# Older token's shares on ScalarE, reciprocal deviations for two tiles at a time, final norm at a round's end

**Profile.** The page is one execution under the profiler, slowest core; times in us unless marked ns, Lnnn a source line. Parts: engine busy times, 40 slices in busy tenths (PEclk is TensorE's granted clock), DMA queues, the critical chain, the costliest instruction groups (busy, mean ns, idle before and its releaser), DMA issues.

```text
span 2544.8 us, 37583 instructions; the slowest of 8 cores (2516.3 to 2544.8 us)
## 1 busy us (share of the span) xinstructions
PE 2025.0 (80%) x13456; PEld 868.9 (34%) x13456; DVE 1606.5 (63%) x2826; ACT 1066.9 (42%) x1197; POOL 1231.1 (48%) x1316
## 2 busy tenths in 40 slices
PE   3618797987979798898979788797988969798846
PEld 1203242433424243343424234342433324243322
DVE  1416666666766667676676667666666756677555
ACT  2311453625434362535534253443624245363632
POOL 0425527254472726446283635627264552826344
PEclk8759898998989899898989999898998989999978
DMA  9894455564556566455557655555665555565331
GB/s 238 295 300 120 126 154 147 159 166 120 133 161 167 138 160 177 114 147 149 152 151 197 141 128 145 137 152 148 158 177 126 142 130 159 141 154 161 94 90 58
DMA packets 302755, 388.97 MB, mean 153 GB/s; under 512 B 215792, under 2 KB 215920, under 8 KB 298992
## 3 DMA queue, kind: packets, MB, share of 16 engines
q1 hardware_dynamic: 280976, 307.91, 46.6%
q10 hardware_dynamic: 21600, 78.65, 10.5%
HBM read 292.11 MB, written 44.04 MB: 132 GB/s over the span
## 4 chain that ended last, share of the span: by engine, by line
PE 38%; POOL 28%; DMA 13%; DVE 10%; ACT 6%; issue 4%; SPq 2%; POOLq 0%; DVEq 0%; ACTq 0%
PE pj L557 9%; POOL oa L1129 9%; DMA h2T<-ht 8%; PE pj L581 6%; POOL yb L1118 6%; PE pj L625 5%; POOL kT L1111 4%; PE av L536 4%; POOL small L1098 3%; ACT P L968 3%; PE pj L604 3%; POOL small L1097 3%; DVE small L720 2%; DVE small L721 2%; PE sA L456 2%
## 5 line engine op out<-in xcount | busy, mean ns | idle before, releaser
L1097 POOL TENSOR_SCALAR small<-small 128x1 f32<-128x1 f32 x256 | 103.3, 404 | 892.4 <-DVE small L722 884.3
L1129 POOL TENSOR_SCALAR oa<-h2T,small 128x512 f32<-128x512 bf16 x256 | 416.1, 1641 | 87.5 <-DMA h2T<-ht 79.4
L557 PE MATMUL pj<-xk,ring 128*128 128x512 bf16 x1024 | 271.7, 409 | 219.2 <-DVE xk L847 219.2
L968 ACT ACTIVATE P<-sA,small 128x1024 bf16<-128x1024 f32 (+2 forms) x304 | 311.2, 1024 | 250.7 <-PE sA L518 171.0
L968 ACT ACTIVATE P<-sB,small 128x1024 bf16<-128x1024 f32 (+1 forms) x304 | 324.4, 1067 | 206.7 <-PE sB L518 156.4
L490 PE MATMUL sA<-hfm,ring 128*128 128x512 bf16 x960 | 227.3, 392 | 66.2 <-DVE P L772 66.2
L581 PE MATMUL pj<-ring,xr 128*128 128x512 bf16 x1024 | 257.3, 384 | 25.5 <-DVE xr L847 24.9
L536 PE MATMUL av<-vx,P 128*128 128x65 bf16 x4480 | 185.9, 197 | 99.0 <-DVE P L798 98.9
L798 DVE TENSOR_TENSOR P<-P,tri 128x1536 bf16<-128x1536 bf16 (+3 forms) x256 | 162.2, 634 | 158.7 <-ACT P L968 158.7
L604 PE MATMUL pj<-res,kact 128*128 128x512 bf16 x1024 | 249.5, 379 | 0.0
L1111 POOL TENSOR_TENSOR qT<-P 128x512 bf16<-128x512 f32 x128 | 159.9, 1271 | 172.1 <-DVE P L772 172.1
(11 more groups left out here) (78 smaller groups left out, 2989.5 us busy)
## 6 DMA issues: line engine op xcount, KB each, us to landing
xs<-x SPq DMA_DIRECT2D x126, 512.0 KB, 4.8
ring<-wk_bf ACTq DMA_DIRECT2D x90, 512.0 KB, 6.4
ring<-wr_bf SPq DMA_DIRECT2D x64, 512.0 KB, 5.2
out<-yb SPq DMA_DIRECT2D x64, 512.0 KB, 4.8
ring<-wk_bf SPq DMA_DIRECT2D x34, 512.0 KB, 4.7
ring<-wv_bf SPq DMA_DIRECT2D x30, 512.0 KB, 6.7
ring<-wq_bf SPq DMA_DIRECT2D x30, 512.0 KB, 6.0
ring<-wq_bf ACTq DMA_DIRECT2D x30, 512.0 KB, 6.5
```

The lines of the kernel that those rows point to most:

```text
L557: m = e.matmul(pj[dk % 2][:, :], t[:, o:o + 128], xk[:, BS * ci:BS * (ci + 1)], start=ci == 0, stop=ci == 7)
L968: e.activation(out=view(buf, BS * s + qlo, [[2560, 2], [1, BS - qlo]]), in_=view(sS[i % 2], qlo, [[BS, 2], [1, BS - qlo]]), func=AF.Exp, s ...
L1097: e.tensor_scalar(mv[:, 1:2], mv[:, 1:2], eps, None, ALU.add)._wait_ge(v_mv[k], n_t(b, j)).then_inc(g_ve[k], 1)
L1129: i = e.tensor_scalar(um[m % 4], h2T[:, PITCH * c + 15:PITCH * c + 527], om[:, c:c + 1], None, ALU.mult)
```

**Old kernel.**

- median of 3 runs: 2556.97 us (2549.52 to 2558.08)
- profiled execution, its own time: 2546.37 us
- its span, slowest core (4): 2544.8 us
- spans of all cores: 2516.3 to 2544.8 us
- granted TensorE clock, all cores: 0.918 to 0.925 of full speed
- TensorE busy (PE): 2025.0 us, 80%
- VectorE (DVE): 1606.5 us, 63%
- GpSimd (POOL): 1231.1 us, 48%
- ScalarE (ACT): 1066.9 us, 42%
- chain that ended last, by engine: PE 38%, POOL 28%, DMA 13%, DVE 10%, ACT 6%
- `older` (L1129, POOL): 416.1 us in 256, 9% of the chain
- k projection (L557, PE): 271.7 us busy, 219.2 us idle ahead of it, released by the mix

**Reference program.**

```python
def layer(x):                                   # x: 32 x 2048 x 1024, float32
    x = x + layernorm(attn(layernorm(x)))
    return x + layernorm(ffn(layernorm(x)))
def attn(h):                                    # 16 heads of 64, banded: 512 back, blocks of 512
    q, k, v = rope(h @ Wq.T + bq), rope(h @ Wk.T + bk), h @ Wv.T + bv
    return softmax(mask(q @ k.T / 8)) @ v @ Wo.T + bo
def ffn(h):
    prev = shift_by_one_token(h)
    xr, xk = mu_r * h + (1 - mu_r) * prev, mu_k * h + (1 - mu_k) * prev
    return sigmoid(xr @ W_r.T) * (square(relu(xk @ W_k.T)) @ W_v.T)
```

**Change tried.** Three things change. `older` moves from GpSimd's program to ScalarE's: its first four ahead of round 0, the others behind the evictions of rounds 0 to 2. For the norms `w` and `y`, `rstd_pair` takes two tiles in one addition and one power, and stands ahead of the rotary sums of the later column groups. The final norm of a tile stands at the end of its round on ScalarE, its residual sum at the start of the next round on VectorE, and the stores of tiles 1 to 3 behind the rounds, with a semaphore each. Some weight loads and `put_h2(it, 0)` change their place in the order.

```diff
 def use points:
-            use("wq", it + 1, p, at(it, "q%d" % p))
-            use("wk", it + 1, p, at(it, "k%d" % p))
+            use("wq", it + 1, p, at(it, "q%d" % p) if p < 3 else at(it + 1, "r0"))
+            use("wk", it + 1, p, at(it, "k%d" % p) if p < 3 else at(it + 1, "r0"))
 program_sync:
-                if fin and r >= 6:
-                    put_out(it - 1, r - 6)
+                if fin and r == 7:
+                    put_out(it - 1, 0)
...
-                put_out(it - 1, 2)
-                put_out(it - 1, 3)
+                for tj in range(1, 4):
+                    put_out(it - 1, tj)
...
-                put_h2(it, 0)
             load_cs(it + 1, 3)
             if att:
-                for tj in range(1, 4):
+                for tj in range(4):
                     put_h2(it, tj)
 program_vector:
+                        if r >= 6:
+                            final(b, r - 6)
                         gate(b, 2 * r - 8)
...
                         stats_f(b, r - 4)
-                        if r > 4:
-                            final(b, r - 5)
...
+                final(b, 2)
                 final(b, 3)
 program_scalar:
+        def older(b, m):
+            c, om = m % 8, (omk, omr)[m // 8]
+            if m == 0:
+                e.wait_ge(d_hx[0], n_two(b, 2))
+                e.wait_ge(d_hx[1], n_two(b, 3))
...
+            i = e.activation(out=um[m % 4], in_=h2T[:, PITCH * c + 15:PITCH * c + 527], func=AF.Identity,
+                             scale=om[:, c:c + 1])
+            if m >= 4:
+                i._wait_ge(v_mix, n_mix(b, m) - 4)
+            i.then_inc(a_u, 1)
...
                     exp(it, r, 2)
-                if fin and r > 4:
-                    norm_f(b, r - 5)
+                if fin and r == 0:
+                    older(b, 4)
...
                 evict(r, 1)
+                if fin and r < 3:
+                    older(b, (5, 8, 12)[r])
...
                 evict(r, 2)
+                if fin and r < 3:
+                    older(b, (6, 9, 13)[r])
                 evict(r, 3)
+                if fin and r == 0:
+                    older(b, 7)
+                elif fin and r < 3:
+                    older(b, (10, 14)[r - 1])
+                    older(b, (11, 15)[r - 1])
+                if fin and r > 4:
+                    norm_f(b, r - 5)
...
                 norm_y(it, 0)
+                norm_y(it, 1)
             load_weights(e, at(it, "k0"))
-            if att:
-                norm_y(it, 1)
             load_weights(e, at(it, "q1"))
             if att:
                 norm_y(it, 2)
+                norm_y(it, 3)
             load_weights(e, at(it, "k1"))
-            if att:
-                norm_y(it, 3)
-            for p in (2, 3):
-                load_weights(e, at(it, "q%d" % p))
-                load_weights(e, at(it, "k%d" % p))
+            load_weights(e, at(it, "q2"))
+            if att:
+                for m in range(4):
+                    older(it, m)
+            load_weights(e, at(it, "k2"))
 program_gpsimd:
+        def rstd_pair(k, b, i):
+            var, rs = lnp[k, i]
+            n = n_p(b, 2 * i)
+            e.tensor_scalar(var, var, EPS, None, ALU.add)._wait_ge(v_mv[k], n_t(b, 2 * i + 1)).then_inc(g_ve[k], 1)
+            e.tensor_tensor(rs, var, mhalf2, ALU.pow)._wait_ge(g_ve[k], n).then_inc(g_rs[k], 1)
+            for t in range(2):
+                stt, mv, r1, n1 = lns[k, 2 * i + t]
+                o = e.tensor_scalar(n1[:, :], mv[:, 0:1], r1[:, :], -1.0, ALU.mult, ALU.mult)._wait_ge(g_rs[k], n)
+            o.then_inc(g_nm[k], 1)
...
             rope_sum(it + 1, 0, 0)
             if att:
-                rstd("w", it, 0, EPS)
-                rstd("w", it, 1, EPS)
+                rstd_pair("w", it, 0)
                 add_x(it, 0)
-                rstd("w", it, 2, EPS)
+                rstd_pair("w", it, 1)
                 add_x(it, 1)
-                rstd("w", it, 3, EPS)
                 add_x(it, 2)
+                rstd_pair("y", it, 0)
+                add_x(it, 3)
             rope_sum(it + 1, 0, 1)
             if att:
-                rstd("y", it, 0, EPS)
-                add_x(it, 3)
-                rstd("y", it, 1, EPS)
-            rope_sum(it + 1, 1, 0)
-            if att:
-                rstd("y", it, 2, EPS)
-            rope_sum(it + 1, 1, 1)
-            if att:
-                rstd("y", it, 3, EPS)
-            rope_sum(it + 1, 2, 0)
-            rope_sum(it + 1, 2, 1)
-            rope_sum(it + 1, 3, 0)
-            if att:
-                for m in range(4):
-                    older(it, m)
-            rope_sum(it + 1, 3, 1)
+                rstd_pair("y", it, 1)
+            for p in range(1, 4):
+                rope_sum(it + 1, p, 0)
+                rope_sum(it + 1, p, 1)
```

More of the change, by code:

```diff
@@ L48, in build_core, with view @@
     wbf = {n: nc.dram_tensor(n + "_bf", [128, 8 * D], BF16).ap() for n in ("wv", "wq", "wk", "wr", "wk2")}
+    def view(t, off, dims):
+        full = t[:, :]
+        return bass.AP(full.tensor, off, [[full.shape[1], 128]] + dims)
     sb = lambda name, shape, dtype: st.enter_context(nc.sbuf_tensor(name, shape, dtype))
@@ L81, in build_core @@
     bvb = sb("bvb", [128, 8], BF16)
-    small = sb("small", [128, 16 + 2 + 8 + 16 * 16], F32)
+    small = sb("small", [128, 16 + 2 + 8 + 16 * 16 + 1], F32)
     omr, omk, neg4, mhalf = small[:, 0:8], small[:, 8:16], small[:, 16:17], small[:, 17:18]
+    mhalf2 = view(small, 17, [[0, 2]])
     rc = [small[:, 18 + 4 * i:22 + 4 * i] for i in range(2)]
-    lns = {}
+    lns, lnp = {}, {}
     for k in range(4):
+        o = 26 + 64 * k
         for i in range(4):
-            o = 26 + 16 * (4 * k + i)
-            lns["xwyf"[k], i] = (small[:, o:o + 12], small[:, o + 12:o + 14], small[:, o + 14:o + 15],
-                                 small[:, o + 15:o + 16])
+            lns["xwyf"[k], i] = (small[:, o + 12 * i:o + 12 * i + 12], small[:, o + 48 + 2 * i:o + 50 + 2 * i],
+                                 small[:, o + 56 + i:o + 57 + i], small[:, o + 60 + i:o + 61 + i])
+        for i in range(2):
+            lnp["xwyf"[k], i] = (view(small, o + 49 + 4 * i, [[2, 2]]), small[:, o + 56 + 2 * i:o + 58 + 2 * i])
     ps = lambda name, cols: st.enter_context(nc.psum_tensor(name, [128, cols], F32))
@@ L111, in build_core @@
     a_cast, a_v, a_exp, a_tanh, a_rel = sem("a_cast"), sem("a_v"), sem("a_exp"), sem("a_tanh"), sem("a_rel")
-    a_on, a_hy, a_fn = sem("a_on"), sem("a_hy"), sem("a_fn")
+    a_on, a_hy, a_fn, a_u = sem("a_on"), sem("a_hy"), sem("a_fn"), sem("a_u")
     g_ve = {k: sem("g_ve_" + k) for k in "xwyf"}
@@ L116, in build_core @@
     g_nm = {k: sem("g_nm_" + k) for k in "wyf"}
-    g_rope, g_y, g_u, g_col, g_cast = sem("g_rope"), sem("g_y"), sem("g_u"), sem("g_col"), sem("g_cast")
+    g_rope, g_y, g_col, g_cast = sem("g_rope"), sem("g_y"), sem("g_col"), sem("g_cast")
     two = lambda name: [sem("%s%d" % (name, i)) for i in range(2)]
@@ L126, in build_core @@
     d_cs = [sem("d_cs%d" % i) for i in range(3)]
[L127 to L131, removed]
+    d_yo = [sem("d_yo%d" % i) for i in range(4)]
     SC0 = [8 * sum(len(slots_of(i)) for i in range(it)) for it in range(NIT + 1)]
@@ L152, in n_wo, with n_p @@
         return 8 * it + j + 1
+    def n_p(b, j):
+        return 2 * b + j // 2 + 1
     def n_mix(b, m):
@@ L350, in put_out @@
             e.dma_start(out=out[BS * b + 128 * tj:BS * b + 128 * (tj + 1), :], in_=y[tj])._wait_ge(
-                v_out, n_t(b, tj)).then_inc(d_yo[tj % 2], 16)
+                v_out, n_t(b, tj)).then_inc(d_yo[tj], 16)
         def put_h2(it, tj):
@@ L421, in program_sync @@
                 load_x(it, 3, True)
-                put_h2(it, 0)
             load_cs(it + 1, 3)
             if att:
-                for tj in range(1, 4):
+                for tj in range(4):
                     put_h2(it, tj)
-        for sl in range(2):
-            e.wait_ge(d_yo[sl], n_two(NIT - 1, 3))
+        for tj in range(4):
+            e.wait_ge(d_yo[tj], 16 * NIT)
     def program_tensor(e):
@@ L827, in wo_bias @@
                 if it > 0:
-                    e.wait_ge(d_yo[tj % 2], n_two(it - 1, tj))
+                    e.wait_ge(d_yo[tj], 16 * it)
                 else:
@@ L847, in mix @@
             e.scalar_tensor_tensor(dst[:, BS * c:BS * (c + 1)], h2T[:, PITCH * c + 16:PITCH * c + 528], mu[:, c:c + 1],
-                                   um[m % 4], ALU.mult, ALU.add)._wait_ge(g_u, n_mix(b, m)).then_inc(v_mix, 1)
+                                   um[m % 4], ALU.mult, ALU.add)._wait_ge(a_u, n_mix(b, m)).then_inc(v_mix, 1)
         def fold(hh):
@@ L995, in norm_w @@
             e.activation(out=y[tj], in_=y[tj], func=AF.Identity, scale=rs[:, :], bias=nm[:, :])._wait_ge(
-                g_nm["w"], n_t(it, tj)).then_inc(a_on, 1)
+                g_nm["w"], n_p(it, tj)).then_inc(a_on, 1)
         def norm_y(it, tj):
@@ L1006, in norm_y @@
```

(14 more changed lines are left out.)

**Estimate beforehand.** TensorE was taken as bound by a chain across engines: `ht`, DMA transpose into `h2T`, scaling and mixing before the feed-forward projection. Gains near 3, 2.5 and 1 make 6 us a block, 90 us in 15 blocks: 2467 us, 2410 to 2545.

**Effect.** The kernel now needs 3.7% less time.

| | before | after |
|---|---|---|
| median of 4 executions | 2555.22 us (2549.52 to 2558.08) | 2462.18 us (2458.24 to 2552.13) |
| ratio, with its 95% interval | | 0.9633 (0.9605 to 0.9662) |
| span of the slowest core in the profiled execution | 2544.8 us | 2456.7 us |
| granted TensorE clock, all cores | 0.918 to 0.925 | 0.932 to 0.940 |

The change takes 94 us off (0.0367 x 2555.22).

A forecast was written before the change was run, and what follows sets the result against it.

The forecast's parts named there:

- the landing of the last transpose: Arrival of the last DMA transpose of `ht` in `h2T`: earlier because first `ht` tiles come as a pair, gaining 2.5 us a block.
- the lag from there to the k projection: From last transpose's arrival to feed-forward projection's start: about 14 us instead of 16.7, a gain near 3 us a block.
- the final norm: Moved later, it frees ScalarE of waits of 6.3 us a block, of which 1 us was counted as gain.
- the later rounds: Attention rounds after the first, with the other older-token shares on ScalarE: no loss was counted there.
- The shares' own price: One older-token share on ScalarE: 0.62 us, half of a 1024-wide pass over `ht` at 1.24; four cost 2.5 us.
- The strongest way to a slower kernel: Transposes set their arrival, which stays; first round runs behind it with bubbles, 3 us more a block, 2600 us; slower: 0.12.

**Why the prediction was right.**

The prediction was 2467 us, the kernel took 2462: 6 us a block were forecast, and the blocks of the two traces differ by 5.7. That the sum held is partly luck, for its terms did not hold alike. In us a block, the landing of the last transpose was to gain 2.5 and gained 4.5; the lag from there to the k projection was to gain near 3 and gained 0.6; the final norm was to gain 1 and its stretch gained 1.6; the later rounds were to lose nothing and lost 0.9.

**The landing.** The prediction let the last transpose land 2.5 us earlier, because the norms of two tiles come as a pair. The first share, which waits for it, starts 4.5 us earlier (47.1 us after the output projection's start instead of 51.5), and the pairs are hardly why: with the norms tile by tile and the rest as changed it starts at 47.6, and the kernel saved 105 us instead of 94, intervals overlapping. The second tile did come earlier, 28.0 us after the output projection's start instead of 31.7 in the block around 1,450 us, but it is the last tile whose transpose lands last. The main cause of the gain is one that the prediction did not price, the new order of the loads. Before, ScalarE issued four weight loads of 512 KB beside its last normalised tile, and they met the last transpose. With the weight loads and the last rotary tables alone at their new places the kernel before took 65 us less, and its first share started at 47.3, nearly where the changed kernel has it. With the tables alone it took 19 us less; that leaves about 46 us for the weight loads. The stretch from the last tile to the first share, 9.2 us on average before and 10.3 with the tables alone moved, is 6.7 with the weight loads moved too. The earlier tables, in turn, freed the normalised tiles from waiting for a transpose: 45.7 us of such waits fell to 5.1 with the tables alone moved. The loads slow the last transpose and do not start it later: in the block around 1,450 us it was issued 0.02 us behind its tile with the loads moved and without, and from issue to landing it took 9.9 us on average with the tables alone moved, 6.4 with the weight loads moved too. The Trainium skill's page "DMA: Bandwidth & Descriptors", section "Queues, rings and completion order", says that each DMA engine takes turns, packet by packet, between the queues that have work for it. The shorter landing with the loads moved agrees; no run here shows the turns.

**The lag behind the landing.** Forecast was 16.7 to about 14 us from the first share to the k projection, since four shares are short on ScalarE and no longer stand ahead of GpSimd's key sums. In the traces it went from 16.9 to 16.3 only. The mechanism was right and the pairs hid it: with the shares alone moved (and the tables) the lag was 14.7 us, and with all but the pairs 14.3. The pairs stand ahead of the rotary sums, and the sums come later: the last query sum ended 50.6 us after the output projection's start with the pairs and 47.0 without. ScalarE's first exponential waited for a query sum instead of following the shares. The shares' own price was well sized: 0.72 us each (0.62 was estimated) against 1.64 on GpSimd.

**The later rounds.** The prediction gave back nothing there. With the shares on ScalarE the r projection's inputs come later: between the two traces its idle time rose from 25.5 to 47.7 us over the run. With the shares alone moved, TensorE waited 2.95 us ahead of it in the block around 1,450 us and then ran at a granted clock of 0.75 for 12 us, where it had run at 1.00; in that block of the changed kernel the wait was as long and the clock behind it 1.00, so not every block pays this. With the shares alone moved the stretches from the k projection to the end of the feed-forward output grew by 2.0 us a block, so the shares alone save about 20 us, not the 40 that 2.7 us in 15 blocks would be.

**The final norm.** One us a block was counted, of 6.3 that ScalarE waited ahead of it. Between the two traces the stretch from the end of the feed-forward output to the next output projection lost 1.6 us; alone the later norm saves 21 us, 1.4 a block. In the changed kernel, undoing it costs 43 us. About half of that lies behind the landing, where the lag is 17.9 us instead of 16.3: the last query projection takes 6.0 us on average instead of 4.5, and in the block around 1,450 us it ran at a granted clock of 0.56 behind a wait of 4.08 us, where the changed kernel has 1.00 behind 2.78. Why the wait is longer there is open.

**The strongest way to a slower kernel** was that the transposes, not the norms, set the landing, so that it stays, and that the first round then runs behind it with bubbles, 3 us more a block. The transposes did set the landing, but the loads that slowed them had moved, so it did not stay. The first round did become the limit in part: the transposes took 197 us (8%) of the chain that ended last before the change and take 11 us after it. In the block around 1,450 us the chain now goes through the last rotary sums and projections into the first exponentials. This took away most of the gain in the lag and did not make the lag longer than before.

**The parts lean on one another.** The shares are worth about 20 us alone, about 47 with the other parts changed but the norms tile by tile (105 less 58), and 70 with the pairs in place. With the pairs, shares on GpSimd stand behind the sums that the pairs delay: the last transpose landed at 47.5 us after the output projection's start and the first share stood at 51.4. The loads and the later final norm together, with the shares on GpSimd and without the pairs, saved about 58 us, less than the 65 of the loads alone; the last transpose landed at 49.6 us there instead of 47.0, and why is open. So the loads are the largest part when each is added alone to the kernel before, and the shares the dearest to undo in the changed kernel (70 us, against 42 for the weight loads and 43 for the final norm).

**What to carry to other kernels.**

Price every line of a diff that changes where a DMA is issued, also the ones that the description leaves out: here the moved weight loads were worth about 46 us by themselves and the part that the change was named for about 20. When a transfer stands on the critical path, read which other transfers are issued in the same microseconds, on any queue, and whether they can wait until it has landed. And undo each part alone, and add each alone: the shares were worth 20 us one way and 70 the other, and a sum that comes out right can be made of terms that do not.

**What the runs showed of the hardware.**

The mixes on VectorE went faster when the shares left GpSimd, which I had not expected. The instructions on the mixed tiles, min, median and max ns, before:

```profile
L847 DVE SCALAR_TENSOR_TENSOR xk<-h2T,csts,oa x128: 740/1172/1755, 268.3 to 2489.4; 128x512 bf16<-128x512 bf16 x128
```

and after:

```profile
L853 DVE SCALAR_TENSOR_TENSOR xk<-h2T,csts,oa x128: 742/746/753, 269.9 to 2398.9; 128x512 bf16<-128x512 bf16 x128
```

In the kernel before, 111 of these 128 mixes ran beside a share alone, 1.17 us at the median, and 15 beside a key sum of GpSimd's, 1.74 us; beside ScalarE's shares they take 0.75. The mixes that write `xr` are the same operation and were seldom slower:

```profile
L847 DVE SCALAR_TENSOR_TENSOR xr<-h2T,csts,oa x128: 736/746/1180, 293.8 to 2506.0; 128x512 bf16<-128x512 bf16 x128
```

Of these, 76 ran with no GpSimd instruction beside them, 0.75 us at the median, and 52 beside a share, 0.74, with some up to 1.18. The page "SBUF — State Buffer" of the Trainium skill, section "SBUF: two separate sides", says that VectorE and GpSimd have a pair of ports in common, which a VectorE operation with two SBUF inputs and a GpSimd operation that reads SBUF lock against each other, the first one for its whole instruction. The traces agree in part: this mix reads `h2T` and `um`, and every slow one ran beside a GpSimd instruction. But beside a share of 1.56 us a mix was lengthened by 0.43 us and ended 0.33 us ahead of the share, and some mixes beside a share were not slowed at all.
